# Filler matmuls at five late places of a decoder layer's TensorE program

**Profiler page.** One profiled execution on the slowest core, in us unless ns is written; L12 is line 12 of the kernel. 1 busy time (PEld: TensorE's weight loads), 2 busy tenths in 40 slices (PEclk: granted clock), 3 DMA queues, 4 the chain that ended last, 5 costly groups with the idle time before them and its releaser, 6 DMA issues.

```text
span 277.4 us, 6359 instructions; the slowest of 8 cores (274.6 to 277.4 us)
## 1 busy us (share of the span) xinstructions
PE 252.0 (91%) x2168; PEld 225.1 (81%) x2168; DVE 171.2 (62%) x569; ACT 201.5 (73%) x758; POOL 89.5 (32%) x83
## 2 busy tenths in 40 slices
PE   8989989999999999999999999998598889979750
PEld 8889888998999888898999898888377778869640
DVE  1578565663547652445884443759829785786945
ACT  3899499776799896975889789899537899624300
POOL 6041131103323331331236124422513656340620
PEclk9999999999999999999999999999779999999795
DMA  7996921035300112330010124200233100001000
GB/s 171 306 325 179 255 88 38 20 98 139 82 27 19 41 40 58 98 80 0 2 39 2 39 62 101 69 0 1 61 76 94 40 1 4 0 0 40 0 38 38
DMA packets 11407, 19.23 MB, mean 69 GB/s; under 512 B 2288, under 2 KB 2800, under 8 KB 11376
## 3 DMA queue, kind: packets, MB, share of 16 engines
q1 hardware_dynamic: 11376, 18.83, 24.4%
HBM read 11.48 MB, written 1.05 MB: 45 GB/s over the span
## 4 chain that ended last, share of the span: by engine, by line
PE 58%; DVE 19%; DMA 7%; ACT 5%; SPq 5%; issue 4%; POOL 1%; POOLq 1%; DVEq 0%; ACTq 0%
PE bank_qk L327 12%; PE bank_y L332 11%; DMA mask_sb<-in_mask 6%; PE bank_pt L327 5%; PE bank_scores L390 5%; PE bank_hc L401 4%; PE bank_pt L484 4%; DVE p_sb L880 3%; PE bank_qk L460 3%; PE bank_pv L501 3%; SPq L253 3%; PE bank_hc L327 3%; DVE mem L919 3%; ACT e_sb L627 2%; PE bank_scores L475 2%
## 5 line engine op out<-in xcount | busy, mean ns | idle before, releaser
L681 ACT ACTIVATE p_sb<-p_sb,negmax 128x128 f32<-128x128 f32 x128 | 49.7, 392 | 6.0 <-DVE negmax L880 5.9
L1001 POOL TENSOR_TENSOR p_sb<-p_sb,rsum 128x512 f32<-128x512 f32 x32 | 34.4, 1078 | 48.1 <-DVE rsum L887 45.9
L627 ACT ACTIVATE e_sb<-bank_scores,negmax 128x128 f32<-128x128 f32 x128 | 45.1, 385 | 4.5 <-DVE negmax L817 4.1
L978 POOL TENSOR_TENSOR vn<-v_sb,rsum 128x512 f32<-128x512 f32 x16 | 16.7, 1043 | 65.1 <-DVE rsum L823 65.1
L880 DVE CUSTOM_DVE_ANT_0 p_sb<-bank_scores,tbias 128x128 f32<-128x128 f32 x128 | 29.2, 286 | 8.9 <-PE bank_pt L484 5.4
L1009 POOL TENSOR_TENSOR h_lo<-h_sb,h_hi 128x512 fp32r<-128x512 f32 x16 | 21.8, 1367 | 36.0 <-ACT h_hi L711 22.3
L627 ACT ACTIVATION_READ_ACCUMULATOR e_sb<-bank_scores,negmax 128x1 f32 x128 | 28.7, 225 | 0.0
L681 ACT ACTIVATION_READ_ACCUMULATOR p_sb<-p_sb,negmax 128x1 f32 x128 | 24.2, 189 | 0.0
L332 PE MATMUL bank_y<-wpj_hi,h_lo 128*128 128x256 f32 x64 | 20.0, 312 | 2.5 <-POOL h_lo L1009 2.3
L817 DVE TENSOR_REDUCE negmax<-bank_scores 128x8 f32<-128x1024 f32 x16 | 19.5, 1219 | 4.0 <-PE bank_scores L390 3.9
L833 DVE TENSOR_TENSOR v_sb<-bank_qk,vb_sb 128x512 f32<-128x512 f32 x16 | 11.0, 688 | 16.3 <-PE bank_qk L327 15.1
(11 more groups left out here) (160 smaller groups left out, 740.7 us busy)
## 6 DMA issues: line engine op xcount, KB each, us to landing
k_stack<-kz_hi SPq DMA_DIRECT2D x32, 64.0 KB, 2.0
q_stack<-q_hi SPq DMA_DIRECT2D x32, 64.0 KB, 2.0
pT<-in_weights SPq DMA_DIRECT2D x5, 256.0 KB, 5.8
r_sb<-in_weights SPq DMA_DIRECT2D x5, 256.0 KB, 9.7
c_raw<-in_cT SPq DMA_DIRECT2D x4, 256.0 KB, 3.7
h_sb<-in_weights SPq DMA_DIRECT2D x4, 256.0 KB, 10.2
x<-in_weights SPq DMA_DIRECT2D x4, 256.0 KB, 9.8
x_res<-in_x SPq DMA_DIRECT2D x4, 256.0 KB, 2.7
```

What stands on the lines that cost most here:

```text
L627: last = act.activation(e_sb[:, s, hh, b, :], SS[:, hh, s * T + b * P:s * T + (b + 1) * P], ACT.Exp, bias=negmax1[:, hh, s, b:b + 1], accu ...
L681: last = act.activation(p_sb[:, j % 2, h, :], p_sb[:, j % 2, h, :], ACT.Exp, scale=-1.0, bias=negmax2[:, j % 2, h:h + 1], accum_out=sums2[ ...
L978: pool.tensor_tensor(vn[:, :, :].rearrange("p b (h d) -> p b h d", d=HD), v_sb[:, d % 2, :, :].rearrange("p b (h d) -> p b h d", d=HD), rs ...
L1001: pool.tensor_tensor(p_sb[:, j % 2, :, :], p_sb[:, j % 2, :, :], rsum2[:, j % 2, :].unsqueeze(2).to_broadcast([P, REP, P]), ALU.mult)\
```

**Old kernel.**

- time, median of 3 runs: 279.46 us (279.15 to 279.73)
- the profiled execution: its time: 279.23 us
- its span on the slowest core (core 3): 277.4 us
- spans of the eight cores, 0 to 7: 276.9, 276.3, 276.1, 277.4, 275.0, 275.6, 274.6, 277.3 us
- mean granted TensorE clock, lowest and highest core: 0.967, 0.979
- busy on core 3: TensorE, VectorE, ScalarE, GpSimd: 91%, 62%, 73%, 32%
- chain that ended last, by engine: TensorE, VectorE, DMA: 58%, 19%, 7%

**Computes.**

```python
x = _layernorm(x + self_attention(x))                    # 16 heads of 64, softmax over the axis of queries
x = _layernorm(x + cross_attention(x, ctx, deltas, mask))# 16 heads of 16, 4 groups of keys, bias by time
h = jnp.square(jax.nn.relu(jnp.einsum('bsd,fd->bsf', x, W_fc)))
y = jnp.einsum('bsf,df->bsd', h, W_proj)
def step(mem, _):
    reset = spike_fn(mem - THRESHOLD)
    mem_new = BETA * mem + y - reset * THRESHOLD
    return (mem_new, spike_fn(mem_new - THRESHOLD))
_, spks = jax.lax.scan(step, mem0, None, length=NUM_STEPS)
x = _layernorm(x + jnp.sum(spks, axis=0) / NUM_STEPS)
```

**Modification.** Five calls of `keep_warm` are added to TensorE's order of calls, 27 matmuls in all. Each call first waits for the last read of the bank QK that was asked for in program order. Nothing else is changed.

```diff
-            ffn_up(3); weights_T(19); scores_x(22); scores_x(23); weights_T(20); x1_transposed(3); weighted_values(8)
+            ffn_up(3); weights_T(19); scores_x(22); keep_warm(5); scores_x(23)
+            keep_warm(3); weights_T(20); keep_warm(6); x1_transposed(3); weighted_values(8)
...
-            ffn_down(10); x2_transposed(3); ffn_down(11); ffn_up(12); ffn_up(13); ffn_up(14); ffn_up(15); ffn_down(12)
+            ffn_down(10); keep_warm(6); x2_transposed(3); ffn_down(11); ffn_up(12)
+            ffn_up(13); ffn_up(14); ffn_up(15); keep_warm(7); ffn_down(12)
```

**After the run.** Change in run time: -1.0%.

The change took the kernel from 279.46 us to 276.64 us, medians of five runs each (275.88 to 277.36 after). The ratio is 0.9895, with a 95% interval of 0.987 to 0.9919: a gain of 1.05%, or 2.9 us. All ratios are worked out from the fast executions of both kernels, without the few that took over 1.5% longer while some cores ran at a lower clock, and can differ by up to 0.2% from the quotient of the two medians.

The account below looks back on a forecast made before the run. TensorE was taken as held up by short VectorE and GpSimd chains, then by half-clock work. Gains of 2 us early and 0.4 us late made 2.4 us: 279.46 - 2.4 = 277.1 us, range 275.4 to 278.8.

Parts of the forecast that it names:

- That the waits cause the low clock, and activity prevents it: Between 200 and 205 us: TensorE waits for short chains, then works at granted clock 0.50; fillers should keep the clock up.
- That the fillers fit the waits: Estimated 0.23 us per matmul: six take 1.4 of 1.56 us before x1's transposes, seven 1.6 of 1.94 before down projection.
- the sum: For the slowest core, 2.4 us gained in all: 279.46 - 2.4 = 277.1 us.
- The forecast way to the slower side: Fillers outlast shorter waits, delay transposes and down projection at five places, clock falls anyway: 280.3 us; chance of slower 0.06.
- The loss at the first place, 3.1 us: Early place: query projection loses about 1.95 us, transposes and weighted values about 1.1 us more; about 3.1 us available.
- That the queue of the keys' copies lets the scores gain only 2 us: Queries' copies share a queue with the keys' copies, running until about 203.6 us, so next scores gain only about 2 us.
- That the late place gives up to 1.4 us, some of it lost to GpSimd's chain: Down projection late in the kernel: up to 1.4 us on cores whose clock fell, some of it meeting GpSimd's own chain.
- The early term: Early place's share of the forecast gain on the slowest core: 2 us, limited by the queue of the keys' copies.
- the late one: Late place's share of the forecast gain on the slowest core, around the down projection: 0.4 us.

**Why the prediction was right, and which of its steps missed.**

**The main cause.** The three early fillers keep TensorE at its full clock of 2.4 GHz over about 7 us in which it had run at 1.2 GHz for 3 to 7 us, depending on the core, so that the work behind three short waits no longer runs at half speed. On core 3 that work, from the last transposes of x1 to the first scores of the fourth group, took 10.70 us instead of 13.54 us, without idle time in either kernel. With the early fillers alone the kernel had a ratio of 0.9896 to the kernel before, with the late ones alone 1.0007, and with all five 0.9895. The stretch between two fixed events around the early place (from the transposes of x2 of group 1 to those of group 2) shrank from 35.5 to 37.0 us to 34.1 us on every core, in the change and with the early fillers alone, and did not shrink with the late ones alone.

**That the waits cause the low clock, and activity prevents it: right.** Without fillers TensorE had three waits of 1.28, 1.00 and 1.56 us with 0.48 and 0.66 us of work between them on core 3, and the clock fell in the last of them (on three other cores before it); it then ran at 0.50 although it was busy without a pause. With one matmul at each place, same order and same waits, the clock fell on all eight cores, and the kernel had a ratio of 0.9982, no gain that stands clear of the measurement. The Trainium skill, TensorE: Matmul & The Clock Gate, section "What's actually happening", puts it so: "the default state is throttled, and activity releases the throttle." This case's traces agree: on core 3 the granted clock is 0.50 from 200 to 205 us behind those waits before, and 1.00 from 200 to 205 us with the waits filled.

**That the fillers fit the waits: right, with less room than the sum had.** A filler matmul was put at 0.23 us, half of the 0.46 us that each took at the start of the program, taken as the low clock. The record of the granted clock reads 1.00 there; what speaks for the low clock is that two passes of one product shape took 0.77 us right behind those matmuls and 0.40 us a microsecond later. In the change a filler took 0.25 to 0.28 us. The three early groups take 1.28, 0.83 and 1.50 us, and 0.18, 0.33 and 0.22 us of the three waits are left. The transposes of x1 did not move, 9.41 against 9.40 us after the event before them. The seven matmuls before the down projection left no idle time; it started 9.33 to 9.40 us after the last transposes of x2, against 9.25 to 9.39 us with the early fillers alone, so that group fits with nothing to spare. With the early fillers doubled the transposes of x1 moved by 1.8 us and the kernel lost about 1.9 us against the change, of the 2.9 us gained. The forecast way to the slower side, fillers outlasting the waits and the clock falling all the same, came in no run: where they outlasted them, the clock stayed up.

**The loss at the first place, 3.1 us: about right for the slowest core, too much for the others.** Core 3 got 2.8 us there (36.97 to 34.13 us). Two cores whose clock had come back sooner got 1.4 and 1.5 us, and the mean of the eight is 2.1 us.

**That the queue of the keys' copies lets the scores gain only 2 us: wrong.** The step took the end of that queue, 203.6 us in the trace before, as fixed and as what the next scores wait for. They did not wait for copies: TensorE came to them without idle time in both kernels, and they started as soon as the work ahead of them was done, 20.11 us instead of 22.94 us after the transposes of x2 of group 1. That is the whole 2.8 us. The queue was free 13.6 us after that event on core 3, instead of 14.5 us, as one of its issues took 0.58 instead of 1.44 us, but that did not matter. On core 2 in the change, the same issue took 1.54 us and the queue was busy until 14.7 us, and with the early fillers alone it was busy until 14.3 to 14.7 us on four cores; on all of them the scores started at 20.1 us all the same.

**That the late place gives up to 1.4 us, some of it lost to GpSimd's chain: the loss of the matmuls was right, what took the gain was not GpSimd, and the fillers are not shown to bring it.** Before, the clock fell there on two cores of eight, 0 and 3. On those the last matmul began 2.0 and 1.8 us earlier in the change, counted from the transposes of x2 of group 2. About 1.3 us of that is the down projection at the full clock; the other 0.69 and 0.55 us lie ahead of it, where the clock had not fallen yet. VectorE's spike count for group 2, which stands ahead of that step's work in VectorE's order, had waited 1.5 to 2.1 us for the store of group 1's result before, depending on the core, and waited 1.3 to 1.4 us in the change and in the kernels with the early fillers alone, the late ones alone and one matmul each.

The distance from the transposes of x2 of group 2 to the end shrank by only 0.8 and 0.7 us. What took the rest is the single result buffer: the last spike count could start only when the result of group 2 had been stored out of it. That store also left later than it might, as two small VectorE operations of its normalization took 1.25 and 1.14 us instead of 0.15 and 0.16 us, since they now met a GpSimd subtraction.

With the early fillers alone no core fell there in the profiled execution, nor with one matmul each. But the wait ahead of the down projection was shorter there (1.17 to 1.34 us and 1.01 to 1.14 us) than before (1.50 to 2.07 us, with the falls behind 2.07 and 1.94 us and none behind 1.94 us on core 2). In other executions with the early fillers alone some cores have a mean granted clock of 0.973 to 0.978, against 0.981 and more in the profiled one, and no trace tells where it fell. So whether the late fillers prevent a fall stays open; what is shown is that without them the kernel had the same ratio, within about 0.5%.

**The sum.** It had 2.4 us, 2 us early and 0.4 us late. Measured are 2.9 us, and the kernel with the early fillers alone has the same ratio. The early term was too small by 0.8 us on core 3, for a wait that was not there; the late one was not needed. The two misses pull in opposite directions, so that the total came out near the forecast is partly luck.

**What to carry to other kernels.**

Look for a row of short waits on TensorE ahead of a stretch in which it is fully busy at a granted clock of 0.50; the busy share shows nothing there, since slow passes count as busy. Fill each wait with matmuls that nobody reads, into a bank already read, and make each group a few tenths of a microsecond shorter than its wait, counted at the full clock: 14 matmuls with 0.2 to 0.3 us left at each place gained 2.9 us, 28 gave back two thirds of that, and one at each place gained nothing clear. Before a queue of copies is taken as the next limit, look whether the engine has idle time ahead of the instruction that reads them. Then read what ends the last wait of the kernel: a faster product behind a store that still holds the buffer is worth less than it looks.

**What the runs showed of the hardware.**

The clock fell in a stretch in which no single idle time of TensorE is over 1.6 us (1.28, 1.00 and 1.56 us on core 3 before, with 0.48 and 0.66 us of work between them), on all eight cores, and came back after 3.4 to 6.8 us. Single waits of 1.5 to 2.1 us late in the kernel, with unbroken work ahead of and behind them, were followed by a fall on two cores and by none on the other six in the same execution.

Two VectorE operations on 2 columns took eight and seven times as long (1.25 and 1.14 us against 0.15 and 0.16 us) when they met GpSimd's subtraction of 512 columns; each ended when a GpSimd operation did. The Trainium skill, SBUF — State Buffer, section "SBUF: two separate sides", says that a GpSimd instruction, or a VectorE operation with two inputs in that memory, holds the port pair that the two engines share for the whole instruction, and the other engine waits until it ends. The trace agrees: two GpSimd subtractions ran from 256.89 us for 2.65 us, the second from 258.23 us, and the two slow operations fill 256.94 to 258.19 us and 258.42 to 259.56 us.
